# Third block's experts ranked by token count on chip: two with 128 slots, six in pairs of 96 and 32 side by side in the array

## What was changed

The experts are ranked on chip by their numbers of tokens. Ranks 0 and 1 have 128 slots each and go through the form of before (`lone`). Ranks 2 to 4 have 96 slots and ranks 5 to 7 have 32; they are run in pairs (2,7), (3,6), (4,5), in which four products with 32 stationary columns stand side by side in the array, three for the larger expert and one for the smaller (`twin`). In these the tokens are stationary and the weights move, so the result is turned by TensorE between the two products, and a unit of each expert is held at the same time. The three pairs come first. Each gathered block has 128 slots, five blocks instead of eight, so `p2` has 640 columns. The order is read by SyncE as register values, so the units of the experts are requested only after the ranking (`order_ready`); the two spare slots now serve these units too. Tokens beyond an expert's slots go through a second pass over all eight experts (`rest2`), which is skipped if there are none. The expert loops are written out instead of being loops on chip.

```diff
-WIDE_TURNS = (U_E2 - U_SH) // WIDE
-assert U_SH % RING == 0 and U_E2 - U_SH == WIDE * WIDE_TURNS + 1
+WIDE_TURNS = (U_E3 - U_SH) // WIDE
+assert U_SH % RING == 0 and U_E3 - U_SH == WIDE * WIDE_TURNS
 
 
 def place(u):
 
     if u < U_SH:
         return u % RING, u // RING
-    if u < U_E2:
+    if u < U_E3:
         turn, at = divmod(u - U_SH, WIDE)
         return (RING + at, turn) if at < SPARE else (at - SPARE, EARLY_TURNS + turn)
-    turn, at = divmod(u - U_E2, RING)
-    return at, EARLY_TURNS + WIDE_TURNS + turn
+    turn, at = divmod(u - U_E3, RING)
+    return (RING + 1, WIDE_TURNS + turn) if at == 0 else (at - 1, EARLY_TURNS + WIDE_TURNS + turn)
...
+BIG, SMALL_CAP = 3 * P // 4, P // 4
+PASSES = ((2, 7), (3, 6), (4, 5), (0,), (1,))
+SLOTS2 = len(PASSES) * P
+UPE2 = FT2 // 3
+ORDER2 = [(r, U) for ranks in PASSES for U in range(UPE2) for r in ranks]
+BLOCK = [ranks[0] * P for ranks in PASSES]
+LONE = [len(ranks) == 1 for ranks in PASSES]
...
-            most = eng.value_load(over[0:1, 0:1], min_val=0, max_val=N)
+            most = eng.value_load(over[0:1, 0:1], min_val=0, max_val=2 * N)
...
-            rounds, rest = divmod(UNITS - U_E2, RING)
-            with sp.Fori(0, rounds) as r:
-                for s in range(RING):
-                    sp.wait_ge(sem(f"slot{s}_used"), r + place(U_E2)[1])
-                    sp.dma_start(ring[:, s, :],
-                                 weights[bass.ds(r * RING + (U_E2 + s), 1)].rearrange("o p n -> (o p) n")
-                                 ).then_inc(sem(f"slot{s}_full"), 16)
-            for s in range(rest):
-                slot, turn = place(U_E2 + rounds * RING + s)
+            sp.wait_ge(sem("order_ready"), 1)
+            expert = {}
+            for m, (r, U) in enumerate(ORDER2):
+                if U == 0:
+                    expert[r] = sp.value_load(over[0:1, 2 + r:3 + r], min_val=0, max_val=E2 - 1)
+                slot, turn = place(U_E2 + m)
                 sp.wait_ge(sem(f"slot{slot}_used"), turn)
-                sp.dma_start(slot_tile(slot), weights[U_E2 + rounds * RING + s]).then_inc(sem(f"slot{slot}_full"), 16)
+                sp.dma_start(slot_tile(slot),
+                             weights[bass.ds(expert[r] * UPE2 + (U_E2 + U), 1)].rearrange("o p n -> (o p) n")
+                             ).then_inc(sem(f"slot{slot}_full"), 16)
+            for u in range(U_L3G, UNITS):
+                slot, turn = place(u)
+                sp.wait_ge(sem(f"slot{slot}_used"), turn)
+                sp.dma_start(slot_tile(slot), weights[u]).then_inc(sem(f"slot{slot}_full"), 16)
...
+            def experts2():
+                g.wait_ge(sem("pw2_ready"), 1)
+                for i in range(len(PASSES)):
+                    if i:
+                        g.wait_ge(sem("turn2"), i)
+                    g.tensor_copy(pe_in2, p2[:, :, BLOCK[i]:BLOCK[i] + P]).then_inc(sem("stage2"), 1)
...
+            def dispatch2(onehot, before):
+                width = onehot.shape[2] // 2
                 for k in range(KD):
                     for c in range(2):
                         if k:
-                            pe.wait_ge(sem(("xsel2_a", "xsel2_v")[c] + t), k)
+                            pe.wait_ge(sem(("xsel2_a", "xsel2_v")[c]), before + k)
                         for h in range(NH):
-                            last = mm(ps[:, c, :], xn[:, h, k * P:(k + 1) * P],
-                                      p2f[:, h, c * 512:(c + 1) * 512], start=h == 0, stop=h == NH - 1)
-                        last.then_inc(sem("xsel2_done" + t), 1)
-                pe.wait_ge(sem("xsel2_a" + t), KD)
-                pe.wait_ge(sem("xsel2_v" + t), KD)
-
-                def unit2(U):
-                    return slot_tile(OVW) if t else unit(U_E2 + U)
-
-                def combine(i):
+                            last = mm(ps[:, c, 0:width], xn[:, h, k * P:(k + 1) * P],
+                                      onehot[:, h, c * width:(c + 1) * width], start=h == 0, stop=h == NH - 1)
+                        last.then_inc(sem("xsel2_done"), 1)
+                pe.wait_ge(sem("xsel2_a"), before + KD)
+                pe.wait_ge(sem("xsel2_v"), before + KD)
...
+            def lone(i):
+                for F in range(FT2):
+                    u, ft = unit2_at(i, F // 3), F % 3
+                    if F == 1:
+                        down(0)
+                        pe.wait_ge(sem("pwe2_ready"), i + 1)
+                    if ft == 0:
+                        arrived(u)
+                    for k in range(KD):
+                        b = (ft * 12 + k) * P
+                        last = mm(ps[:, F % 2, 0:P], unit(u)[:, b:b + P], xsel2[:, k, BLOCK[i]:BLOCK[i] + P],
+                                  start=k == 0, stop=k == KD - 1)
+                    last.then_inc(sem("up2"), 1)
+                    if F == 0:
+                        if i:
+                            combine2(i - 1, pwe2, y2)
+                        turn2(i, pe_in2)
+                    elif F > 1:
+                        down(F - 1)
+                down(FT2 - 1)
...
+            def twin(i):
+                T = twin_before(i) * UPE2
+
+                def owner(U, j):
+                    return unit2_at(i, U, j == 3)
+
+                def up(U):
+                    arrived(owner(U, 0))
+                    arrived(owner(U, 3))
+                    for k in range(KD):
+                        for j in range(4):
+                            c = BLOCK[i] + 32 * j
+                            w = unit(owner(U, j)).rearrange("p (f b n) -> p f b n", f=3, b=12)
+                            last = mm(ps[32 * j:32 * j + 32, U % 2, 0:3 * P], xsel2[:, k, c:c + 32], w[:, :, k, :],
+                                      start=k == 0, stop=k == KD - 1)
+                    last.then_inc(sem("up2"), 1)
+
+                def turn(U):
+                    pe.wait_ge(sem("h2_ready"), T + U + 1)
+                    for f in range(3):
+                        last = nc.tensor.transpose(ps[:, U % 2, f * P:(f + 1) * P], h2[:, f * P:(f + 1) * P],
+                                                   ident[:, :])
+                    last.then_inc(sem("h2_turn"), 1)
+
+                def down(U):
+                    pe.wait_ge(sem("h2T_ready"), T + U + 1)
+                    for c in range(2):
+                        for f in range(3):
+                            b = (f * 12 + KD) * P + c * HD
+                            for j in range(4):
+                                last = mm(ps[32 * j:32 * j + 32, 2 + c, 0:HD], h2T[:, f, 32 * j:32 * j + 32],
+                                          unit(owner(U, j))[:, b:b + HD], start=U == 0 and f == 0,
+                                          stop=U == UPE2 - 1 and f == 2)
+                                if c and f == 2 and j >= 2:
+                                    used(owner(U, j), last)
+                        if U == UPE2 - 1 and c == 0:
+                            last.then_inc(sem("y2_first"), 1)
+
+                for U in range(UPE2):
+                    if U == 1:
+                        pe.wait_ge(sem("pwe2_ready"), i + 1)
+                    up(U)
+                    if U == 0:
+                        if i:
+                            combine2(i - 1, pwe2, y2)
+                        turn2(i, pe_in2)
+                    else:
+                        down(U - 1)
+                    turn(U)
+                down(UPE2 - 1)
+
+            def experts2():
+                pe.wait_ge(sem("w2T_ready"), 1)
+                bias2()
+                pe.wait_ge(sem("onehots_ready"), 2)
+                dispatch2(p2, 0)
+                for i in range(len(PASSES)):
+                    if LONE[i]:
+                        lone(i)
+                    else:
+                        twin(i)
+                combine2(len(PASSES) - 1, pwe2, y2)
...
+            def rest2():
+                done, ups, mids = len(PASSES), ups_before(len(PASSES)), FT2 * lone_before(len(PASSES))
+                pe.wait_ge(sem("w2T_ready"), 2)
+                bias2()
+                pe.wait_ge(sem("onehots_ready"), 3)
+                dispatch2(pvf, KD)
...
+                for i, ranks in enumerate(PASSES):
+                    def weight():
+                        act.wait_ge(sem("turn2"), i + 1)
+                        A(pwe2, ps[:, 1, P:3 * P], ACT.Copy).then_inc(sem("pwe2_ready"), 1)
+
+                    at = ranks[0] * FT2
+                    if LONE[i]:
+                        for F in range(FT2):
+                            if F == 1:
+                                weight()
+                            act.wait_ge(sem("up2"), ups_before(i) + F + 1)
+                            A(mid2[F % 2], ps[:, F % 2, 0:P], ACT.Relu, bias=fb1p[:, at + F:at + F + 1]
+                              ).then_inc(sem("mid2"), 1)
+                    else:
+                        weight()
+                        for U in range(UPE2):
```

(134 more changed lines are left out.)

169 lines of the change are left out of this document (89 added, 80 removed).

## The computation

```python
def _L2_ffn_ref(x, W1, b1, W2, b2, Wr1, br1, Wr2, br2):
    E = 8; K = 2; D = 768; F = 4 * D
    h = jax.nn.relu(jnp.einsum('bsd,hd->bsh', x, Wr1) + br1)
    score = jnp.einsum('bsd,ed->bse', h, Wr2) + br2
    _, idx = jax.lax.top_k(score, K)
    mask = (jax.nn.one_hot(idx, E) > 0).any(axis=-2)
    w = jax.nn.softmax(jnp.where(mask, score, -jnp.inf), axis=-1)
    out = jnp.zeros_like(x)
    for e in range(E):
        mid = jax.nn.relu(jnp.einsum('bsd,fd->bsf', x, W1[e]) + b1[e])
        ye = jnp.einsum('bsf,df->bsd', mid, W2[e]) + b2[e]
        out = out + w[..., e:e + 1] * ye
    return out
...
    x = x + _L1_ffn_ref(_layernorm(x, axis=-1)[None], ...)[0]
    x = x + _L2_gnn_ref(_layernorm(x, axis=-1), src, dst, ...)
    x = x + _L2_ffn_ref(_layernorm(x, axis=-1)[None], ...)[0]
    x = x + _L3_gnn_ref(_layernorm(x, axis=-1), edge_index, ...)
    x = x + _L3_ffn_ref(_layernorm(x, axis=-1)[None], ...)[0]
```

## Where the time went without the edit

| | |
|---|---|
| time before, median of 3 runs | 2709.29 us (2706.74 to 2719.71) |
| profiled execution, its own time | 2703.72 us |
| its span in the trace | 2702.1 us |
| mean granted TensorE clock | 0.896 |
| PE busy | 2153.7 us (80%) |
| PEld busy (weight loads, overlap PE) | 1284.6 us (48%) |
| DVE, ACT, POOL busy | 523.4, 533.1, 289.6 us |
| HBM read | 683.86 MB, 253 GB/s over the span |
| L1125 PE MATMUL (up), x2304 | 287.0 us busy, 275 ns each |
| L1103 PE MATMUL (down), x768 | 278.2 us busy, 486 ns each |

### Profiler output for the unedited kernel

The page is one execution under the profiler, slowest core; times in us unless marked ns, Lnnn a source line. Parts: engine busy times, 40 slices in busy tenths (PEclk is TensorE's granted clock), DMA queues, the critical chain, the costliest instruction groups (busy, mean ns, idle before and its releaser), DMA issues.

```text
span 2702.1 us, 34006 instructions
## 1 busy us (share of the span) xinstructions
PE 2153.7 (80%) x14544; PEld 1284.6 (48%) x14544; DVE 523.4 (19%) x875; ACT 533.1 (20%) x935; POOL 289.6 (11%) x383
## 2 busy tenths in 40 slices
PE   9999999998676665667777656565679999999977
PEld 5743476336552222233333222222557777777743
DVE  6047501771550000000000000000520000000021
ACT  1069513981310000000000000000311111111100
POOL 1137501760200000000000000000200000000000
PEclk9999999998789788888878888778779999999979
DMA  5520022004018999999999999999106777777713
GB/s 185 150 81 1 14 92 105 1 1 175 36 70 361 428 429 429 429 429 427 428 428 429 428 427 422 429 423 427 48 0 222 290 291 286 287 289 290 282 36 152
DMA packets 80323, 686.36 MB, mean 254 GB/s; under 512 B 42953, under 2 KB 42953, under 8 KB 43346
## 3 DMA queue, kind: packets, MB, share of 16 engines
q1 hardware_dynamic: 80210, 684.67, 62.5%
HBM read 683.86 MB, written 0.79 MB: 253 GB/s over the span
## 4 chain that ended last, share of the span: by engine, by line
PE 52%; DMA 28%; ACT 9%; DVE 5%; issue 4%; SPq 1%; POOL 0%; DVEq 0%; POOLq 0%; ACTq 0%
DMA ring<-in_weights 15%; DMA late<-in_weights 13%; PE ps L1125 9%; PE ps L1103 9%; PE ps L573 7%; ACT ps L1325 5%; PE ps L942 3%; PE ps L953 3%; PE ps L881 2%; PE ps L708 2%; ACT late L1300 2%; PE ps L722 1%; PE ps L585 1%; PE ps L688 1%; PE ps L617 1%
## 5 line engine op out<-in xcount | busy, mean ns | idle before, releaser
L942 PE MATMUL ps<-ring,scratch 128*32 128x256 f32 x3120 | 234.6, 447 | 156.4 <-DMA ring<-in_weights 156.4
L1125 PEld LDWEIGHTS ps<-scratch,ring 128*128 128x128 f32 x2304 | 286.1, 192 | 50.1 <-issue 1.6
L1125 PE MATMUL ps<-scratch,ring 128*128 (+1 forms) x2304 | 287.0, 275 | 0.8 <-issue 0.8
L1103 PE MATMUL ps<-ring,scratch 128*128 128x384 f32 x768 | 278.2, 486 | 0.0
L1601 DVE TENSOR_TENSOR scratch<-ps,qTs 128x1024 f32<-128x1024 f32 x192 | 231.2, 1223 | 203.1 <-ACT ps L1325 201.1
L942 PEld LDWEIGHTS ps<-ring,scratch 128*32 128x32 f32 x3120 | 105.0, 125 | 284.6 <-DMA ring<-in_weights 197.9
L1325 ACT ACTIVATE ps<-ps,bgr 128x1024 f32<-128x1024 f32 x192 | 204.9, 1084 | 30.3 <-PE ps L708 28.8
L708 PE MATMUL ps<-late 64*128 64x512 f32 x768 | 199.4, 624 | 10.8 <-DVE scratch L1601 9.8
L1724 DVE TENSOR_TENSOR scratch<-scratch,ps 128x128 f32<-128x128 f32 x96 | 27.7, 288 | 918.5 <-ACT scratch L1408 918.5
L942 PE MATMUL ps<-late,scratch 128*32 128x256 f32 x1488 | 121.1, 476 | 88.6 <-DMA late<-in_weights 78.0
L1408 ACT ACTIVATE scratch<-ps 128x128 f32<-128x128 f32 x96 | 26.6, 278 | 754.2 <-PE ps L942 754.2
(11 more groups left out here) (268 smaller groups left out, 2095.7 us busy)
## 6 DMA issues: line engine op xcount, KB each, us to landing
ring<-in_weights SPq DMA_DIRECT2D x221, 2304.0 KB, 20.3
late<-in_weights SPq DMA_DIRECT2D x67, 2304.0 KB, 21.6
qTs<-in_qT SPq DMA_DIRECT2D x32, 96.0 KB, 3.0
x<-in_x SPq DMA_DIRECT2D x1, 768.0 KB, 4.6
out<-x SPq DMA_DIRECT2D x1, 768.0 KB, 3.2
sm<-in_small SPq DMA_DIRECT2D x1, 347.0 KB, 5.2
bgr<-in_small SPq DMA_DIRECT2D x16, 0.8 KB
scratch<-in_edges SPq DMA_DIRECT2D x1, 51.0 KB, 1.9
```

The lines of the kernel that those rows point to most:

```text
L942: last = mm(ps[32 * j:32 * j + 32, 0, 0:2 * P], xe[par][:, 3 * part + kk, :], unit(u)[:, b:b + 2 * P], start=part == 0 and kk == 0, stop=p ...
L1103: last = mm(ps[:, 2 + c, 0:HD], mid2[F % 2], unit2(U)[:, b:b + HD], start=F == 0, stop=F == FT2 - 1)
L1125: last = mm(ps[:, F % 2, 0:CAP2], unit2(U)[:, b:b + P], xsel2[:, k, bass.ds(i * CAP2, CAP2)], start=k == 0, stop=k == KD - 1)
```

## A guess before measuring

TensorE bounds the kernel before, DMA the pairs after: from 2028 us, pairs (264 us of loads) end near 2290, lone experts (132 us) near 2422 against 2559, 137 us less; forecast 2573 us, range 2545 to 2612.

## On the chip

The kernel now needs 4.3% less time.

The kernel takes 2595.4 us (median; 2589.3 to 2598.5) where the kernel before takes 2708.0 us in the same comparison: a ratio of 0.957, 95% interval 0.954 to 0.961. That is 113 us less; 136 were forecast.

What follows compares the result with a forecast made beforehand.

Steps and rivals of the forecast that it cites:

- TensorE's bound is replaced by that of DMA: Six experts run in pairs: bounded by TensorE before, by DMA after; 48 units take 264 us instead of 395.
- at most 9.5 us for TensorE's own step: One pair step: 96 products at most 9.0 us, about 9.5 with three transposes.
- A step of a pair takes 11.0 us: Each pair step loads two units, 4.72 MB, at the second block's 429 GB/s, in 11.0 us.
- a step above 11 us: Smaller doubt for the pairs: turning and lower clock might set the step; each us more costs 24 us.
- the forecast (2028 to 2290 us, 262): Pairs' stretch: first up product near 2028 us, units in by about 2277, last products end near 2290.
- a lower clock: TensorE's own pair step: perhaps 10.5 us instead of about 9.5 at the second block's 0.81 clock.
- Requesting the units only after the ranking costs nearly nothing: Before the pairs: positions at 2002.4 us, first byte near 2006; first up product still near 2028.
- The first up product of the experts at 2028 us: Start of the pairs: gathering falls from 23.7 to about 15 us, but longer slot arithmetic precedes it.
- The two lone experts and the rest: Last two experts stay on TensorE, 132 us, ending near 2422 us; what follows is unchanged.
- The danger named first: Tokens exceed a paired expert's 96 or 32 slots; second pass, about 3450 us; slower overall had chance 0.05.

## Afterwards

### Why the prediction was right in kind, and short in one step

**The main cause.** The kernel became 113 us faster (2708.0 to 2595.4) because six of the eight experts of the third block now go through TensorE in pairs, four products of 32 stationary columns at once. Their stretch fell from 395 to 289 us; no other stretch moved by more than 1 us between the two traces, which differ by 105 us (up to the first product of the experts, 4 us of later routing and a longer slot arithmetic are offset by a shorter gathering, 17 us for 640 columns instead of 24 for 1024). Their up products of one step, 48 instructions of 384 columns, take 4.08 us, and a whole step for two experts 8.4 us, where one expert before took 8.2 us for the same three hidden tiles (66 us for eight units). The Trainium skill, TensorEngine Tiling (Array Packing), section Key Properties, says that tiles work independently, so that one loads weights while another multiplies; the trace agrees, as the 48 instructions stand without a gap although each has a weight load of 0.11 us of its own. Packing did not slow them down either: 12 rounds of four in 4.08 us, the last of 0.49, begin 0.33 us apart, and four instructions of 384 columns one after the other in a lone expert take 1.46 us, so that they begin 0.32 us apart.

**TensorE's bound is replaced by that of DMA: right.** The prediction gave the loading of two units of 2304 KB, 11.0 us, as the price of a step of a pair. With only half the bytes loaded in the pairs their stretch fell from 289 to 217 us and the clock stayed at 1.00, so the loads, not the products, set it. The forecast of at most 9.5 us for TensorE's own step was on the safe side of the 8.4 measured.

**A step of a pair takes 11.0 us: this is what failed.** It took 12.05 us (289.3 over 24). The prediction did name a step above 11 us as a doubt, at 24 us for each us more, but it put that down to the turning (the transposes between the two products) and the lower clock. The prediction took DMA's rate of the second block and assumed that a request always stands ahead of it once the pairs run. It checked only that TensorE's work fits into 11 us, not when that work gives the slots back. A slot pair is released at the end of the down products, which come behind the next step's up products: 8 us into the next step, 9 to 11 us where that step starts at the low clock. The second of two new requests then took 14.2 us to land, 3.2 more than the bytes of both, and DMA stood nearly idle for some 2 us before their first bytes; the profile shows it as a share of 0.92, 379 GB/s over the stretch, and waits for weights that are long (3.5 to 6.4 us) in nine of the 24 steps and short or absent in the others. With the down products moved ahead of the next up products, and nothing else changed, DMA's share was 1.00 at 422 GB/s, the pairs took 265.6 us, and the kernel 2576.3 us. So late release, with the low clock that its waits bring, accounts for 24 of the 27 us by which the pairs' stretch (289) exceeded the forecast (2028 to 2290 us, 262). In that order TensorE waited for no weights, and its own chain with VectorE and ScalarE took 10.6 us a step, 11.07 in the mean: it and the loads are then equally long, so releasing still earlier would gain almost nothing.

The Trainium skill, DMA: Bandwidth & Descriptors, section Anatomy of one DMA, puts a fixed cost of about 2.0 us on a transfer, most of it between the last byte and the semaphore, and states this for transfers that GpSimd issues; here SyncE issues them. The trace agrees in kind: DMA runs dry at about 2069.5 us, and the products that need those bytes start at 2071.8. Request and landing together cost 3.2 us here, and this measured number is the one to plan with.

**The clock: a smaller part.** The prediction put a lower clock at about 1 us at most of TensorE's own step. After waits of 3.5 us and more the clock was at 1.2 GHz, and the up products of such a step took up to 6.9 instead of 4.1 us. The Trainium skill, TensorE: Matmul & The Clock Gate, section HAM oscillation, describes this, a loop that waits for DMA and so starts every turn cold; here it was nine turns of 24. But with idle products put into the waits, which kept the granted clock at 0.99 instead of 0.91, the stretch fell by only 7 us and the kernel not measurably (2593.9 us), as DMA still ran low before new requests (share 0.96). The low clock was mostly a result of the waits, not their cause.

**Requesting the units only after the ranking costs nearly nothing: right.** The prediction let DMA start 3.6 us after the slot positions; it started 3.4 us after them (2010.0 against 2006.65 us). When the first six units were requested as soon as slots were free, the pairs' stretch was 3 us shorter and the kernel the same (2596.6 us).

**The first up product of the experts at 2028 us: late by 4 us.** From the positions to that product the prediction had 25.6 us, and the trace shows 25.8. But the positions came 4.3 us later than before, behind code that the change does not touch, at a clock of 0.65 against 0.76. In the run with half the bytes that clock was 0.74 and the first product came at 2023.2 us. What moves the clock there stayed open.

**The two lone experts and the rest: right.** 132 us were forecast, 132.1 measured, and the tail is unchanged within 1 us. The danger named first, a second pass over all eight experts for tokens beyond the slots, which would have taken the kernel to about 3450 us, did not come about.

**The three pairs first: of little weight.** With the lone experts first the kernel took 2602.9 us, 8 us more, with overlapping intervals, although the opposite, a gain, was expected of it. The reason given ahead of that run, a head start from a fuller ring, was wrong: the six slots hold three steps at most in either order, and the next request waits for the first release all the same.

### What to carry to other kernels

When a change moves a stage from TensorE to DMA, do not price it by bytes over rate alone: write down when each slot is released, add the time from request to landing (here 14.2 us for bytes of 11.0), and see whether the next load is asked for before DMA has moved the last bytes of the one before. That moment is earlier than its landing: here DMA ran dry at 2069.5 us, the products that needed those bytes started at 2071.8, and a request at 2070.59 was too late. If it is not, release earlier: reordering products was worth 19 us here, while keeping the clock up and requesting the first units earlier brought nothing that the times show. The mark of the late release was a DMA share of 0.92 with waits that alternate between short and long; with it put right the share was 1.00. Look then at what TensorE's own chain takes, since here it had become as long as the loads.

### What was not expected of the hardware

With the down products ahead of the next up products nearly every step of the pairs has a gap of 0.7 us for VectorE and one of 1.4 us for ScalarE, and still the granted clock over the stretch was 0.97, while single waits of 3.5 to 6.4 us in the other order brought it to 1.2 GHz for several microseconds (0.91 over the stretch). Yet gaps no longer than 1.4 us did not keep it up everywhere: in four of the 24 steps it fell all the same, and the 48 down products took 5.8 instead of 4.1 us. Why in these four stayed open. Packing did not slow a product down: in the run with half the bytes the 32-column products took 0.49 us each in the middle, as those of 128 columns did before.
